# A selective scan and expert layer: three drive banks, rows of a step in one bank, last scan in halves

**Trace summary.** One profiled execution on the slowest core, in us unless ns is written; L12 is line 12 of the kernel. 1 busy time (PEld: TensorE's weight loads), 2 busy tenths in 40 slices (PEclk: granted clock), 3 DMA queues, 4 the chain that ended last, 5 costly groups with the idle time before them and its releaser, 6 DMA issues.

```text
span 68.7 us, 1686 instructions; the slowest of 8 cores (68.2 to 68.7 us)
## 1 busy us (share of the span) xinstructions
PE 63.3 (92%) x587; PEld 54.7 (80%) x587; DVE 50.4 (73%) x105; ACT 51.7 (75%) x118; POOL 55.1 (80%) x67
## 2 busy tenths in 40 slices
PE   4999999969998999999998699999999999999930
PEld 1358698717897999899996599999898999999810
DVE  4117991989999999999988758979688868656320
ACT  3447679899999999999967949979289995932200
POOL 3019996788799999999997999968999889998000
PEclk9999999999999999999999999999999999999999
DMA  0899999998999999899950000000000000000002
GB/s 1 211 148 263 290 340 272 358 318 300 322 305 362 343 361 365 293 318 352 366 190 17 0 0 0 0 0 10 0 0 0 0 10 0 0 0 10 0 0 76
DMA packets 2584, 10.65 MB, mean 155 GB/s; under 512 B 520, under 2 KB 1032, under 8 KB 2320
## 3 DMA queue, kind: packets, MB, share of 16 engines
q1 hardware_dynamic: 2432, 10.52, 48.6%
q10 hardware_dynamic: 144, 0.02, 0.2%
HBM read 10.41 MB, written 0.13 MB: 153 GB/s over the span
## 4 chain that ended last, share of the span: by engine, by line
PE 69%; DVE 11%; ACT 6%; POOL 5%; issue 4%; DVEq 0%; POOLq 0%; ACTq 0%
PE ps L1205 13%; PE ps L1235 10%; PE ps L1058 7%; PE ps L1210 6%; PE ps L1149 6%; PE ps L939 6%; PE ps L1043 6%; PE ps L1068 3%; DVE ch L698 2%; POOL ET L382 2%; DVE ch L702 2%; PE ps L1225 2%; PE ps L946 2%; ACT L466 2%; POOL ET L390 2%
## 5 line engine op out<-in xcount | busy, mean ns | idle before, releaser
L348 POOL TENSOR_TENSOR diagA<-ident,Aneg 128x256 f32<-128x256 f32 x14 | 8.1, 612 | 3.8 <-DVE Aneg L690 3.8
L534 ACT ACTIVATE dA<-dt,Aneg 128x127 f32<-128x127 f32 x28 | 8.9, 389 | 0.0
L781 DVE TENSOR_TENSOR_SCAN X<-dA,ps 128x512 f32<-128x512 f32 x7 | 8.5, 1219 | 0.4 <-PE ps L1058 0.2
L390 POOL TENSOR_TENSOR ET<-ET,duT 128x512 f32<-128x512 f32 x6 | 7.7, 1276 | 0.1
L399 POOL TENSOR_TENSOR ET<-wgu,ET 128x768 f16<-128x768 f32 x4 | 6.6, 1650 | 0.9 <-ACT ET L551 0.9
L407 POOL TENSOR_TENSOR early<-wgu,early 128x384 f16<-128x384 f32 x8 | 7.3, 920 | 0.0
L1058 PE MATMUL ps<-Bh,ET 128*128 128x1 f32 x56 | 7.0, 245 | 0.2 <-POOL ET L390 0.2
L1058 PEld LDWEIGHTS ps<-Bh,ET 128*128 128x128 f32 x56 | 6.8, 191 | 0.4 <-issue 0.3
L939 PE MATMUL ps<-zeros 128*128 128x512 bf16 x16 | 6.3, 505 | 0.9 <-POOL zeros L327 0.9
L412 POOL TENSOR_TENSOR dA<-wd,dA 128x768 f16<-128x768 f32 x4 | 6.6, 1645 | 0.5 <-ACT dA L562 0.5
L1043 PE MATMUL ps<-diagA,tail 128*128 128x256 f32 x24 | 6.6, 396 | 0.0
(11 more groups left out here) (177 smaller groups left out, 173.4 us busy)
## 6 DMA issues: line engine op xcount, KB each, us to landing
wgu<-w_gu SPq DMA_DIRECT2D x8, 768.0 KB, 17.5
wd<-w_dn SPq DMA_DIRECT2D x2, 1536.0 KB, 20.0
pk<-first SPq DMA_DIRECT2D x1, 257.5 KB, 3.4
xzs<-xz SPq DMA_DIRECT2D x1, 256.0 KB, 4.5
pk<-later SPq DMA_DIRECT2D x1, 193.0 KB, 4.7
xrs<-xr SPq DMA_DIRECT2D x1, 128.0 KB, 15.6
out<-softplus SPq DMA_DIRECT2D x1, 128.0 KB, 1.9
ident<-eye SPq DMA_DIRECT2D x1, 64.0 KB, 3.3
```

Of the source, the lines that this page charges most:

```text
L348: nc.gpsimd.tensor_tensor(diagA[:, h, i:i + PAIR, :], ident[:, :].unsqueeze(1).to_broadcast([P, PAIR, P]), Aneg[:, h * NS + PAIR * s:h * N ...
L390: nc.gpsimd.tensor_tensor(ET[:, s - 1, :, :, :], ET[:, s - 1, :, :, :], duT[:, :].rearrange("p (h d) -> p h d", h=H).unsqueeze(2).to_broad ...
L534: ins = nc.scalar.activation(dA[:, n - PAIR, h, 1:], dt[:, h, T + 1:], ACT.Exp, scale=Aneg[:, h * NS + n:h * NS + n + 1])
L781: nc.vector.tensor_tensor_scan(X[:, n, :, :].rearrange("p k h t -> p (k h t)"), dA[:, n, :, :].rearrange("p k h t -> p (k h t)"), drives(s ...
```

**Timings so far.**

| what | value |
|---|---|
| time, median of 3 runs | 70.48 us (70.45 to 70.48) |
| profiled execution: its own time | 70.5 us |
| profiled execution: span of the slowest core | 68.7 us (all cores 68.2 to 68.7) |
| PE (TensorE) busy | 63.3 us, 92% |
| DVE (VectorE) busy | 50.4 us, 73% |
| ACT (ScalarE) busy | 51.7 us, 75% |
| POOL (GpSimd) busy | 55.1 us, 80% |
| granted TensorE clock, all slices | full |
| one diagonal (L348), POOL | 0.612 us, two in a step |

**Reference program.**

```
dt = softplus(dt_low @ dt_w + dt_b);  A = -exp(A_log)
def step(state, (d, b, c, u)):
    state = state * exp(d[..., None] * A) + (d * u)[..., None] * b[:, None, :]
    y = einsum('bdn,bn->bd', state, c)
y = (y + D * u) * silu(layernorm(x))
x = x + tanh(g_xattn) * y
h = silu(g) * u * routing            # g, u: two projections of layernorm(x), 32 experts of 96 units, top 8
out = x + tanh(g_ffn) * einsum('tei,ehi->th', h, w_down)
```

**Patch.** The drives take three PSUM banks in turn (0, 1, 6) in place of two, so that the drive of step s + 2 waits for the scan of step s - 1. The rows of C for step s and the rows of B for step s + 2 are made together (`rows(s)`) in one bank, banks 2 and 3 in turn, in place of groups of two steps for each. The last drive and decays are laid out by channel half, and the last scan is two scans, each followed by its product. GpSimd makes the diagonals of step 7 behind the multiply of step 2, and the multiply of step 7 and two weight splits ahead of `sz`; ScalarE makes the last decays and the last history ahead of the sigmoid of z. Some short-lived PSUM tiles change their bank.

```diff
-        pdtT = ps[:, 6, 0:DI]
+        pdtT = ps[:, 4, 0:DI]
-        ptail = ps[:, 6, 0:DI]
+        ptail = ps[:, 3, 0:DI]
...
         def drives(s):
-            return ps[:, (s + 1) % 2, :]
-        def brows(g):
-            return ps[:, (3, 6)[g % 2], :].rearrange("p (n t) -> p n t", n=GROUP)
-        crows = ps[:, 2, :].rearrange("p (n t) -> p n t", n=GROUP)
+            return ps[:, (0, 1, 6)[(s - 1) % 3], :]
+        def step_rows(s):
+            return ps[:, 2 + s % 2, :].rearrange("p (n t) -> p n t", n=GROUP)
...
             leave_first()
+            leave_both(2)
             diagonals(7)
-            leave_both(2)
             split_low_half(1, 1, 0)
...
             split_low_half(2, 1, 1)
+            leave_both(7)
             split_low_half(3, 0, 0)
-            leave_both(7)
+            split_low_half(3, 0, 1)
             pool.wait_ge(z_sigmoid, 1)
             pool.wait_ge(zn_ready, H)
             nc.gpsimd.tensor_tensor(sz[:, :, :], zn[:, :, :], ez[:, :, :], ALU.mult).then_inc(sz_ready, 1)
-            split_low_half(3, 0, 1)
...
                 if c % 2:
-                    act.wait_ge(scanned, STEPS - 1)
+                    act.wait_ge(scanned, STEPS - 2)
...
-            act.wait_ge(zn_ready, H)
-            nc.scalar.activation(ez[:, :, :], zn[:, :, :], ACT.Exp, scale=-1.0).then_inc(ez_done, 1)
             own_decay(12)
             own_decay(13)
             hist_decay(7)
+            own_decay(14)
+            own_decay(15)
+            act.wait_ge(zn_ready, H)
+            nc.scalar.activation(ez[:, :, :], zn[:, :, :], ACT.Exp, scale=-1.0).then_inc(ez_done, 1)
...
-            own_decay(14)
-            own_decay(15)
             split_high_half(3, 1)
...
             def drive(s):
-                dve.wait_ge(b_ready, s // 2 + 1)
+                dve.wait_ge(rows_ready, s)
                 dve.wait_ge(scanned0, (1, 2)[s != 1])
-                if s > 2:
-                    dve.wait_ge(scanned, s - 2)
+                if s == 3:
+                    dve.wait_ge(drives_open, 2)
+                elif s > 3:
+                    dve.wait_ge(scanned, s - 3)
...
+            def last_scan(h):
+                if h == 0:
+                    dve.wait_ge(dA_ready, LATE)
+                dve.wait_ge(S_ready, STEPS - 1)
+                half = slice(h * PAIR * T, (h + 1) * PAIR * T)
+                nc.vector.tensor_tensor_scan(last(X)[:, half], last(dA)[:, half], drives(STEPS - 1)[:, half], 0.0,
+                                             ALU.mult, ALU.add).then_inc(scanned, 1)
...
-            for s in range(1, STEPS):
+            for s in range(1, STEPS - 1):
                 scan(s)
                 if s + 2 < STEPS:
                     drive(s + 2)
-                if s < STEPS - 1:
-                    product(s)
-                else:
-                    for h in range(H):
-                        last_product(h)
+                product(s)
+            for h in range(H):
+                last_scan(h)
+                last_product(h)
...
+            def rows(s):
+                if s == -1:
                     pe.wait_ge(Bh_kept, 1)
+                elif s == 0:
                     pe.wait_ge(driven0, H)
                 else:
+                    pe.wait_ge(driven, s)
+                if s >= 2:
+                    pe.wait_ge(prod_done, s - 1)
+                first, end = (0 if s + 2 < STEPS else PAIR), (GROUP if s >= 0 else PAIR)
+                for k in range(first, end):
+                    row = PAIR * (s + 2) + k if k < PAIR else NS + PAIR * (s - 1) + k
+                    ins = mm(step_rows(s)[:, k, :], selT[:, row:row + 1].to_broadcast([PARTS, P]), bc[:, :], start=True,
+                             stop=True)
+                ins.then_inc(rows_ready, 1)
...
-            b_rows(0)
-            c_rows(0)
+            rows(-1)
+            rows(0)
             both_exponents(2)
-            b_rows(1)
             states(1)
+            rows(1)
             both_exponents(3)
...
+                if s == STEPS - 2:
+                    rows(s + 1)
                 if s >= STEPS - 4:
                     keep_pace(FILL_STEP if s == STEPS - 3 else FILL_STEP // 2)
-                if s in (2, 4, 6):
-                    c_rows(s // 2)
-                if s + 1 < STEPS:
-                    states(s + 1)
-                if s in (1, 3):
-                    b_rows((s + 3) // 2)
+                states(s + 1)
+                if s < STEPS - 2:
+                    rows(s + 1)
                 if s + 3 < STEPS:
                     both_exponents(s + 3)
                 add_products(s - 1)
```

More of the change, by code:

```diff
@@ L128, in build, with last @@
         early = sb("early", [P, 4 * 2 * H * CU])
+        def last(tile):
+            return tile[:, LATE - PAIR:, :, :].rearrange("p n h t -> p (n h t)")
         def slot(c):
@@ L191, in pv @@
             return ps[:, 4 + h, 0:L]
-        pdtT = ps[:, 6, 0:DI]
+        pdtT = ps[:, 4, 0:DI]
         pduT = ps[:, 5, 0:DI]
-        ptail = ps[:, 6, 0:DI]
+        ptail = ps[:, 3, 0:DI]
         brow0 = ps[:, 2, :].rearrange("p (n t) -> p n t", n=PAIR)
         def first_args(h):
-            return ps[:, (4, 6)[h], 0:PAIR * P]
+            return ps[:, (4, 7)[h], 0:PAIR * P]
         def args(s):
@@ L204, in drives @@
         def drives(s):
-            return ps[:, (s + 1) % 2, :]
-        def brows(g):
-            return ps[:, (3, 6)[g % 2], :].rearrange("p (n t) -> p n t", n=GROUP)
-        crows = ps[:, 2, :].rearrange("p (n t) -> p n t", n=GROUP)
+            return ps[:, (0, 1, 6)[(s - 1) % 3], :]
+        def step_rows(s):
+            return ps[:, 2 + s % 2, :].rearrange("p (n t) -> p n t", n=GROUP)
         Y = ps[:, 7, 0:DI]
         def YT(h):
-            return ps[:, (6, 3)[h], 0:T]
+            return ps[:, (1, 6)[h], 0:T]
         pgsum = ps[:, 6, 0:E]
@@ L279, in build @@
                                                    sem("S_ready"))
-        dA_ready, b_ready, c_ready, driven, scanned, prod_done, y_added = (
-            sem("dA_ready"), sem("b_ready"), sem("c_ready"), sem("driven"), sem("scanned"), sem("prod_done"),
+        dA_ready, rows_ready, driven, scanned, prod_done, y_added = (
+            sem("dA_ready"), sem("rows_ready"), sem("driven"), sem("scanned"), sem("prod_done"),
             sem("y_added"))
@@ L533, in own_decay @@
                 for h in range(H):
-                    ins = nc.scalar.activation(dA[:, n - PAIR, h, 1:], dt[:, h, T + 1:], ACT.Exp,
+                    at = (h * PAIR + n % PAIR) * T
+                    own = dA[:, n - PAIR, h, 1:] if n < NS - PAIR else last(dA)[:, at + 1:at + T]
+                    ins = nc.scalar.activation(own, dt[:, h, T + 1:], ACT.Exp,
                                                scale=Aneg[:, h * NS + n:h * NS + n + 1])
@@ L549, in split_high_half @@
                 if c in (5, 6):
-                    act.wait_ge(S_ready, STEPS - 1)
+                    act.wait_ge(S_ready, STEPS - 2)
                 nc.scalar.activation(slot(c)[:, 0, w, :, :].rearrange("p k c -> p (k c)"),
@@ L762, in drive @@
             def drive(s):
-                dve.wait_ge(b_ready, s // 2 + 1)
+                dve.wait_ge(rows_ready, s)
                 dve.wait_ge(scanned0, (1, 2)[s != 1])
-                if s > 2:
-                    dve.wait_ge(scanned, s - 2)
-                row = PAIR * (s % 2)
+                if s == 3:
+                    dve.wait_ge(drives_open, 2)
+                elif s > 3:
+                    dve.wait_ge(scanned, s - 3)
+                here = step_rows(s - 2)[:, 0:PAIR, :]
+                if s == STEPS - 1:
+                    nc.vector.tensor_tensor(
+                        drives(s).rearrange("p (h k t) -> p h k t", k=PAIR, h=H),
+                        du[:, :, T:].unsqueeze(2).to_broadcast([P, H, PAIR, T]),
+                        here.unsqueeze(1).to_broadcast([P, H, PAIR, T]), ALU.mult).then_inc(driven, 1)
+                    return
                 nc.vector.tensor_tensor(
@@ L771, in drive @@
                     du[:, :, T:].unsqueeze(1).to_broadcast([P, PAIR, H, T]),
-                    brows(s // 2)[:, row:row + PAIR, :].unsqueeze(2).to_broadcast([P, PAIR, H, T]),
-                    ALU.mult).then_inc(driven, 1)
+                    here.unsqueeze(2).to_broadcast([P, PAIR, H, T]), ALU.mult).then_inc(driven, 1)
             def scan(s):
@@ L783, in scan, with product @@
                                              ALU.mult, ALU.add).then_inc(scanned, 1)
-            def product(s, first=0, n=PAIR):
-                dve.wait_ge(c_ready, s // 2 + 1)
+            def last_scan(h):
[5 more added lines that the diff above has]
+                                             ALU.mult, ALU.add).then_inc(scanned, 1)
+            def product(s):
+                dve.wait_ge(rows_ready, s + 2)
                 dve.wait_ge(scanned, s)
-                at, row = PAIR * (s - 1) + first, PAIR * (s % 2) + first
```

(42 more changed lines are left out.)

**Outcome.** The edit hardly moved the run time (-0.26%).

The changed kernel takes 70.33 us (median of 20 runs, 70.15 to 70.5) beside 70.48 us for the kernel before (20 runs, 70.33 to 71.0): ratio 0.9974, 95% interval 0.9963 to 0.9985, or 0.18 us less.

The account below looks back on a forecast made before the run. The prediction took TensorE, not VectorE, to bound the step loop. From 70.48 us it added 0.05 for later last states and took off 0.32 for the gain behind them: 70.2 us, range 69.85 to 70.55.

Parts of the forecast that it names:

- the case that had 0.68: Whole kernel: faster than before by over 0.2%, chance 0.68; within 0.2% had 0.18, slower by over 0.2% had 0.14.
- the main cause: Last scan to first half of the layer's input: in halves 3.0 to 3.05 us instead of 3.35, 0.3 less.
- the hand-overs: Behind the last scan, for each half: scan 0.65 us, hand-over 0.1, product 0.4.
- TensorE bounds the step loop: Step loop, 21.73 to 35.39 us: one unbroken run of TensorE; scans wait for its states or come level.
- the third bank gives nothing: Step loop: five drives, about 0.2 us each, give VectorE 1 us back, which becomes waiting for states.
- GpSimd's new order: Step 3: multiply ends near 24.35 us, not 23.70; states start 0.16 us earlier, last states end 0.05 us later.
- TensorE does the same matmuls: Step loop: TensorE's matmuls stay the same, so the 1 us given back to VectorE becomes waiting for states.
- The forecast's way to a slower kernel: Steps 3 and 5: GpSimd's later multiplies hold TensorE 0.5 us more than counted, giving 70.75 us; slower had 0.14.

**Why the prediction was right, and which of its steps missed.**

The forecast was 70.2 us, within 69.85 to 70.55, for a kernel that took 70.48 us; measured 70.33, ratio 0.9974 (0.9963 to 0.9985). It is faster, as forecast; whether by more than 0.2%, the case that had 0.68, the interval leaves open. The direction and the main cause held. Two terms were too small and one was missing. Up to the expert layer they were off by +0.45 us (GpSimd), -0.10 (the halves) and -0.25 (TensorE's order), so that the sum came out this close is partly luck.

**The main cause** of the gain is the last scan in halves of the channels. Only this part, put on the old kernel, gave 70.07 us (ratio 0.994); the whole change with the last scan made whole again took 70.8 us (1.0035). By the start of the expert layer both put its worth at 0.42 us. The second half's scan runs while TensorE sums and turns the first, so that VectorE's wait of 0.58 us for these sums is gone, at the price of 0.16 us for the extra instruction. The forecast had 0.3 to 0.35 us. It had mis-sized the hand-overs: it took 0.4 us for each half's product up to the start of the next instruction, where the trace has 0.34, and the way from the last scan to the first half of the layer's input was 2.93 us, not 3.0 to 3.05.

**TensorE bounds the step loop**, so that the third bank gives nothing: this step held for the kernel as changed. The third bank shortened VectorE's gap behind a scan by 0.2 us, and the time came back as waits of 0.66, 0.30 and 0.44 us for TensorE's states. With the old wait put back alone the kernel took 70.32 us, no change. But VectorE is close behind. The forecast had every scan wait for its states or come level with them; in the old kernel the scan of step 4 began 0.47 us after its states had ended, with VectorE busy up to it. Once TensorE was no longer held by GpSimd, putting the old wait back moved the kernel from 69.77 us (ratio 0.9897) to 69.96 (0.9936), though a gap of 0.43 us on VectorE whose cause is open may be all of that.

**GpSimd's new order** is the step that failed in size. GpSimd now makes the diagonals of step 7 behind its multiply of step 2 and so ahead of the multiply of step 3. The forecast saw this multiply end near 24.35 us in place of 23.70 (measured 24.42, less the 0.38 us by which the first scan started later in that profile). It had TensorE's states of step 3, which need it, start 0.16 us earlier than before, with 0.22 us of row matmuls moved behind them: 0.05 us later in all. The 0.16 compared 24.42 with 24.58, but 24.58 is the end of the rows ahead, and the old kernel's timeline has the states start at 24.42. Now they start at 24.56, 0.14 us behind the multiply's end and not 0.07, and by then TensorE had stood idle for 0.43 us: its matmuls up to there were done 0.23 us earlier than before. With the diagonals alone put back ahead of the multiply of step 2, the kernel took 69.77 us (ratio 0.9897), and the expert layer started 0.50 us earlier. Of this, 0.43 us were lost by the end of the states of step 3, and 0.08 in step 5, for which GpSimd's multiply was still 0.54 us late. States that waited took 1.02 us in the timeline, others 0.95. In the old order more than half of the diagonals' 1.18 us filled idle time: GpSimd waited there for ScalarE's exponential anyway, 0.66 us when nothing was put in.

**"TensorE does the same matmuls"** is the step that was wrong in kind. Their number is the same, but rows behind the states cost 0.08 us less a step than rows ahead of them: with the rows of four steps moved ahead again, the last scan started 0.33 us later. The old kernel had three such places (steps 3, 5 and 7), and its last scan started 0.25 us later than with the new order and no hold. The trace shows where this time goes. The first load of the states' stationary operands begins 0.11 us ahead of their first matmul behind sums of 0.11 us each, and the eight matmuls take 0.95 us; behind rows of 0.055 us each it begins 0.05 us ahead, and they take 1.00. From the first load to the end it is 1.05 to 1.06 us both times. The exponents behind them likewise take 1.08 us with a load 0.05 us ahead, behind rows, and 1.11 with one 0.03 us ahead, behind states. This fits the Trainium skill, "TensorE: Matmul & The Clock Gate", section "Step-by-step: what each phase is for", which says that the next load is pulled ahead under a running matmul; by that rule a load that follows short matmuls has less to hide under, and the trace agrees with the leads above. The same page's section "LDWEIGHTS (loading the stationary operand)" gives P/1.2 ns for a load of P columns, from which an estimate for 128 columns is 107 ns. Eight states with one moving column each add 0.79 us behind the sums here, 99 ns each, so they go at about the pace of their loads.

The sum, from the first scan to the expert layer: -0.42 for the halves, +0.50 for GpSimd's order, -0.25 for TensorE's: -0.17 us, as the profile has it (23.81 to 23.64) and the times have 0.18. The -0.25 is the rest between two runs (23.39 and 23.14), and three places at 0.08 us give 0.24 of it, so next to nothing is left for the parts that no run tested alone: ScalarE's order, the other banks, and GpSimd's order in the last steps.

The forecast's way to a slower kernel, GpSimd holding TensorE in steps 3 and 5 by 0.5 us more than counted, did happen, in both steps, with 0.50 us in all. It did not turn the sign because the halves and the row order together gave 0.67. Behind the expert layer's start nothing changed: from there to the end it took 27.37 us before and 27.38 after, as foreseen.

**What to carry to other kernels.**

A change of many parts that ends near zero is best taken apart: here one part was worth 0.42 us and another cost 0.50, and the kernel with the one line of the latter undone took 69.77 us. Where an engine off the chain waits for a result, work put into the wait is free, and the same work behind it is not: ask of each helper not only when its next result ends, but when the bounding engine could have used it. Split the last instruction of a serial stage in two where another engine waits for its first part.

**What the runs showed of the hardware.**

- The order of the same matmuls on TensorE changed a step from 2.39 to 2.47 us at full clock, without any idle in TensorE's timeline. A busy share of 100% is thus no proof that the work can't get shorter.
- In steps 2 to 7 of every run at full clock, eight state matmuls took 0.95 us when their first load began 0.11 us ahead of the first matmul (behind fp32 matmuls of 128 columns or bf16 ones of 256), 1.00 when 0.05 us ahead (behind bf16 matmuls of 128 columns), and 1.02 when 0.03 us ahead (after a wait for GpSimd), to 0.01 us.
- A drive that waits for the scan just ahead of it starts 0.12 to 0.14 us after that scan's end; one that does not wait starts 0.08 us before it. In both kernels with the stricter wait one drive of five started 0.55 us behind that end; it is open why.
